# Dense expert stage: 25 node tiles taken as 4, 4, 4, 4, 3, 3, 3 in place of 4, 4, 4, 4, 4, 4, 1

## The edit

The list of steps is built so that all steps differ by one tile at most: seven steps of 4, 4, 4, 4, 3, 3, 3 tiles. The number of steps, of matmuls and of the instructions on the other engines stays; widths and offsets change. A step of 3 tiles has 375 nodes and streams 376 columns (an even number), in layer 1 beginning one column early, at columns 1999, 2374 and 2749 of the turned nodes; the step of 1 tile streamed 126, from column 2999. The wait of the bias product finds its step through a table.

```diff
-STEPS = [(s, min(TOK, TILES - s)) for s in range(0, TILES, TOK)]
+N_STEPS = -(-TILES // TOK)
+STEPS = [(s * TOK - max(0, s - TILES % N_STEPS), TOK if s < TILES % N_STEPS else TOK - 1) for s in range(N_STEPS)]
+FIRST_OF_STEP = {at: s for s, (at, n) in enumerate(STEPS)}
...
-                if t % TOK == 0:
-                    pe.wait_ge(mixT_ready, t // TOK + 1)
+                if t in FIRST_OF_STEP:
+                    pe.wait_ge(mixT_ready, FIRST_OF_STEP[t] + 1)
```

## What the kernel has to compute

```python
def _L1_ffn_ref(x, Wr, br, W1, b1, g1, be1, m1, v1, W2, b2, g2, be2, m2, v2, Wo, bo):
    feat = jnp.mean(x, axis=0)
    w = jax.nn.softmax(feat @ Wr + br, axis=-1)
    h = jnp.einsum('bfd,edh->bfeh', x, W1) + b1
    h = jax.nn.relu(_bn(h, g1, be1, m1, v1))
    h = jnp.einsum('bfeh,ehk->bfek', h, W2) + b2
    h = jax.nn.relu(_bn(h, g2, be2, m2, v2))
    y = jnp.einsum('bfeh,ehd->bfed', h, Wo) + bo
    return jnp.einsum('bfed,fe->bfd', y, w)
...
    x = x + _L1_ffn_ref(_layernorm(x, axis=-1)[None], ...)[0]
```

## Where the time went without the edit

| | before |
|---|---|
| median of three runs | 1968.0 us |
| profiled execution | 1968.6 us, span 1966.8 us |
| TensorE busy (matmul), whole span | 1551.0 us, 79% |
| VectorE, ScalarE busy, whole span | 1239.7 us, 950.4 us |
| granted TensorE clock, mean | 0.898 |
| dense stage | from about 1505 us to the end |

### One profiled run, no edit

How to read it: one execution, slowest core, us unless ns; L and a number is a source line. 1 busy time by engine, 2 the same in 40 slices (tenths; PEclk the granted TensorE clock), 3 DMA queues, 4 the chain that set the end, 5 groups by cost and what they waited for, 6 DMA issues and landing times.

```text
span 1966.8 us, 35193 instructions
## 1 busy us (share of the span) xinstructions
PE 1551.0 (79%) x9595; PEld 1371.1 (70%) x9595; DVE 1239.7 (63%) x3013; ACT 950.4 (48%) x1779; POOL 727.5 (37%) x589
## 2 busy tenths in 40 slices
PE   4223087877058888888888877999959999999998
PEld 3123086866058888888888866888846788888887
DVE  5665968777648788787887873222254555555554
ACT  1122053443147777777777750111135466666665
POOL 0481734443337777777777770000010011111100
PEclk9655589889579999999999998999966999999999
DMA  3233383242345656556656648766310000000001
GB/s 114 61 103 120 86 281 114 84 146 75 114 137 178 180 171 183 180 175 181 175 178 180 176 131 310 271 242 242 146 50 0 1 17 17 17 16 16 0 0 65
DMA packets 109727, 242.75 MB, mean 123 GB/s; under 512 B 25570, under 2 KB 62172, under 8 KB 106332
## 3 DMA queue, kind: packets, MB, share of 16 engines
q1 hardware_dynamic: 80956, 177.96, 28.6%
q0 software_dynamic: 28704, 63.94, 9.3%
HBM read 153.77 MB, written 89.69 MB: 124 GB/s over the span
## 4 chain that ended last, share of the span: by engine, by line
PE 57%; DVE 16%; issue 10%; ACT 8%; DMA 4%; POOL 4%; ACTq 1%; SPq 1%; DVEq 0%; POOLq 0%
PE psum L541 33%; PE psum L1138 10%; DVE att3s L1886 4%; ACT att3s L1413 3%; PE psum L1105 3%; PE psum L1123 3%; PE psum L1067 2%; ACT eh L1424 2%; POOL tsrc L805 2%; POOL tdst L804 2%; DVE xn L1556 1%; DVE ytmp L1781 1%; DVE runs L1681 1%; PE psum L1121 1%; DVE stats L1545 1%
## 5 line engine op out<-in xcount | busy, mean ns | idle before, releaser
L888 POOL DMA_INDIRECT msg_d<-msgs x416 | 456.3, 1097 | 196.1 <-DVE msgs L1916 98.2
L541 PE MATMUL psum<-wf2s,eh 128*128 128x256 f32 x2496 | 370.3, 284 | 26.8 <-DVE xws L1904 22.1
L541 PEld LDWEIGHTS psum<-wf2s,eh 128*128 128x128 f32 x2496 | 323.2, 189 | 42.1 <-DVE eh L1909 22.4
L2046 DVE TENSOR_TENSOR h<-h_full,h 128x500 fp32r<-128x500 f32 (+1 forms) x224 | 156.8, 704 | 184.8 <-ACT h L1524 184.7
L904 POOL CAST dw<-dw_full 128x1536 fp32r<-128x1536 f32 x8 | 12.4, 1553 | 643.6 <-PE psum L541 372.3
L1524 ACT ACTIVATE h_full<-psum,shf,scl 128x500 f32<-128x500 f32 (+1 forms) x224 | 162.5, 725 | 133.8 <-PE psum L541 132.9
L1138 PE MATMUL psum<-block_in,owner 128*125 128x256 f32 x900 | 200.1, 380 | 22.4 <-DVE owner L1941 22.4
L1431 ACT ACTIVATE ends_x<-psum 128x256 f32<-128x256 f32 x416 | 160.3, 385 | 110.1 <-PE psum L1123 109.4
L1909 DVE TENSOR_TENSOR eh<-eh_full,eh 128x512 fp32r<-128x512 f32 x208 | 144.1, 693 | 108.2 <-ACT eh L1424 101.5
L1138 PEld LDWEIGHTS psum<-block_in,owner 128*125 128x125 f32 x900 | 167.9, 188 | 48.4 <-issue 22.5
L1424 ACT ACTIVATE eh_full<-psum,eps 128x512 f32<-128x512 f32 x208 | 142.9, 687 | 84.9 <-PE psum L1105 84.9
(11 more groups left out here) (234 smaller groups left out, 2708.0 us busy)
## 6 DMA issues: line engine op xcount, KB each, us to landing
block_in<-msg_d SPq DMA_DIRECT2D x25, 2322.0 KB, 8.6
drow<-in_dst SPq DMA_DIRECT2D x104, 256.0 KB
w_full<-in_w SPq DMA_DIRECT2D x16, 1024.0 KB, 5.7
xw<-xn_d SPq DMA_DIRECT2D x104, 128.0 KB
att<-in_rbf_t SPq DMA_DIRECT2D x312, 40.0 KB
msg_d<-zeros SPq DMA_DIRECT2D x25, 387.0 KB, 12.9
msg_d<-msgs POOLq DMA_INDIRECT x416, 2.5
buf_d<-zeros SPq DMA_DIRECT2D x8, 516.0 KB
```

The source lines that it names most:

```text
L541: ins = pe.matmul(dst, l[i], r[j], start=first and at == 0, stop=last and at == n - 1)
L888: pool.indirect_dma_start(msg_d, bass.IndirectOffsetOnAxis(ap=msgs[b][:, t, D + 1:MSG_ROW].bitcast(I32), axis=0), msgs[b][:, t, :], None, ...
L2046: dve.tensor_tensor(dst[1][:, o, 0:m], h_full[layer][o][:, 0:m], dst[0][:, o, 0:m].bitcast(F32), ALU.subtract).then_inc(low, 1)
```

## Timing with the edit

New time over old: 0.9944, so faster.

The kernel now takes 1957.98 us (median of seven runs, 1956.1 to 1960.75) against 1968.0 us before. By these medians it is 10.0 us less. The ratio of the two kernels over their runs is 0.9944, with a 95% interval of 0.9933 to 0.9955; of 1968.0 us that is 11.0 us less, between 8.9 and 13.2. The profiled execution took 1958.7 us, with a span of 1956.9 us.

A forecast was written before the change was run, and what follows sets the result against it. The prediction took TensorE's matmul stream to bound the dense stage; about 9 us saved in layers 1 and 2 plus 1 us of shrinking waits, from 1968.0 us, gave 1958 us, range 1953.5 to 1963.5.

The forecast's parts named there:

- The mechanism: Dense stage, layers 1 and 2: 126-column matmuls sit on a floor, half their time streaming nothing; the change moves columns between matmuls.
- the larger term: Layers 1 and 2 of the dense stage: 13.4 us falls to 12.3 us, 1.1 us per expert, about 9 us for eight.
- the smaller: Dense stage: 1 us added for waits that shrink, as an even step gives ScalarE and VectorE more time.
- TensorE sets the pace: Dense stage: TensorE is busy 49.55 of 50 us, so its matmul stream counts; waits are worth under 0.5 us in 50.
- a matmul of 376 columns takes 0.171 us: Layers 1 and 2, three-tile steps: estimate by the line through 256 and 500 columns; 72 such matmuls take 12.3 us.
- the sum: One expert, layers 1 and 2: 48 x 0.226 + 24 x 0.1075 = 13.4 us before, 72 x 0.171 = 12.3 us after.
- The drain with three tiles in its last step: End of the kernel: three tiles in the last step in place of one may cost some tenths.
- The feared way to the other side: Layer 1, 376 columns from odd offsets at half pace: 5.6 us more an expert; slower by over 0.2% had 0.06.
- The slower outcome of about 2004 us: Whole kernel's time if layer 1's odd-offset streams ran at half pace; slower by over 0.2% had chance 0.06.

## Review

### Why the prediction was right

The forecast was 1958 us: about 9 us less from layers 1 and 2, and about 1 us less from waits. 1957.98 us was measured. The mechanism and the larger term held. That the total fits to 0.02 us is luck: the runs lie between 1956.1 and 1960.75 us, and in the traces the larger term came out at 9.4 us and the smaller at 0.3.

The main cause, stated outright: in the step of one tile, every matmul streamed 126 columns and took as long as loading its 128 weight columns takes, 0.1075 us; the stream itself needs about 0.06 us (0.059 was measured with 32 weight columns). The rest of each of these 192 matmuls (24 an expert, 8 experts) was TensorE time in which too little streamed, on the one engine that sets the pace. Giving the small step enough columns costs less there than it saves in the other steps. The numbers that show it: with 128 weight columns, twelve matmuls took 1.25 us at 64 streamed columns, 1.29 at 126 and 1.31 at 192; with 126 streamed columns and the weights cut to 96, 64 and 32 columns (a kernel that leaves out the other outputs of that step), they took 1.00, 0.73 and 0.71 us, and the profile's record of one load fell from 188 ns at 128 columns to 165, 136 and 109. So the time is about the longer of the weight load and the stream. With the loads cut in this way, an expert took 52.7 us in place of 53.7: time taken off the small step is time gained.

The Trainium skill's page TensorE: Matmul & The Clock Gate, section LDWEIGHTS, puts a weight load at the number of its columns divided by 1.2 in ns, by which 128 columns would be 107 ns and 96 columns 80 ns, as estimates; these runs agree, with 104 to 109 ns (1.25 to 1.31 us for twelve) and 83 ns.

Point by point:

- That TensorE sets the pace, so that its stream of matmuls is what counts, held: it was busy 49.55 us of 50 in the dense stage before and 49.80 after, and the same number of matmuls went through in less time.
- That a matmul of 376 columns takes 0.171 us, by a straight line through the times at 256 and 500 columns, held: twelve take 2.06 to 2.09 us, 0.172 to 0.174 each.
- That layers 1 and 2 save 1.1 us an expert, about 9 us in all, held: over four whole experts they fell from 141.55 to 136.81 us, 1.19 us each, and over the whole dense stage from 286.5 to 277.1 us, 9.4 in all. The small excess is in the 500-column matmuls of layer 1, which the sum took at layer 2's 0.226 us; twelve of them take 2.75 us, 0.229 each, which adds about 0.07 us to the saving of an expert.
- That about 1 us would come from waits that shrink did not show in full. Over four whole experts the last layer with its waits took 0.17 us less an expert, but over the whole dense stage, with its end, only 0.3 us less (149.6 to 149.3 us). The drain with three tiles in its last step costs some tenths, as was said: the last two experts gave 1.90 us where two of the middle ones give 2.71. In the trace after, TensorE waits 0.32 us for the last low half of the hidden layer, which VectorE makes, at 1945.98 us; in the trace before it runs through there.
- The feared way to the other side, that a stream from an odd column runs at half pace, did not come: in layer 1, from columns 1999, 2374 and 2749, twelve matmuls took 2.06 to 2.09 us, in layer 2, from column 0, 2.06 to 2.07 us. The slower outcome of about 2004 us that was built on it fell with it.
- Evenness is not what pays. Steps of 4, 4, 4, 4, 4, 3 and 2 tiles, with nothing under 250 columns, took 1957.27 us (ratio to before 0.9947, 0.9935 to 0.9959), as good as 4, 4, 4, 4, 3, 3, 3; an expert, read from one cast of weights to the next, took 52.30 us against 52.33, and 53.73 before.
- The same steps ahead of the dense stage, where the raw expert weights are formed, were no part of the sum, and rightly: with the new steps there alone the kernel took 1968.62 us (ratio 1.0003, 0.9994 to 1.0012). In the one trace of the kernel after, that stretch was 1.44 us shorter than before, at a granted clock of 0.64 against 0.56; with the new steps in it and the clock at 0.56 it took 28.61 us, as before. So this part of the difference between the two traces is not the change's.

What stays open is small: why the last layer and its waits shrank by 0.17 us an expert in the middle of the stage was not taken apart, nor why the trace after needed 0.7 us more behind its last add.

### What to carry to other kernels

Before a loop is cut into full steps and a rest, compare what the rest's matmuls stream with what they load: here a matmul with 128 weight columns has a floor of 0.105 to 0.11 us, and at 250 streamed columns it took 0.116 to 0.117 us, just above it. On an engine that is full, move tiles from the full steps into the rest until it is over that floor; beyond it, how even the steps are made no difference here (1957.27 us with a last step of 2 tiles, 1957.98 with three of 3). The price of a width that was never run can be read from two others that lie above the floor, start to start, and not from busy times.

### What was not expected of the hardware

- The stream is slower than one column a cycle. At a granted clock of 1.00, which is 2.4 GHz, 500 columns would then be 0.208 us and 376 columns 0.157; they take 0.226 and 0.172, and 320 take 0.147 (1.76 us for twelve), each 8 to 10% more. The same page of the Trainium skill, section Back-to-back issue gap, gives columns divided by 2.4 plus 2.5 ns for an isolated matmul, an estimate of 211 ns for 500, and about 131 ns at 512 columns for a stream of pairs of load and matmul; the pairs here took 226 ns at 500, and the measurement decides. Why was not tried.
- Matmuls that wait on weight loads of 96 and 64 columns took 83 and 56 ns each (1.00 and 0.67 us for twelve, the latter with 64 streamed columns), 0.87 ns a column, against 0.81 to 0.85 for 128: nearly in proportion, with little that is fixed.
- The stretch ahead of the dense stage, with the same new steps in it, took 27.17 us in one execution at a granted clock of 0.64 and 28.61 us in another at 0.56; the 1.44 us between them are more than an expert gained by the change. A difference of that size between two traces is no effect until its clock has been compared.
